# y kept in PSUM for its two halves and its square, and inverse norms by Ln, Exp and a Newton step in place of powers

## What was changed

y is written back into the PSUM bank psO in place of SBUF: the high half, the square and the low half read it there, and the next mix product waits for the low half (y_low) before it overwrites the bank. The low half now waits for the square, and in every slot the accumulation comes ahead of it on VectorE. The four powers of the norms become: clamp the squares (GpSimd), Ln and Exp with scale -0.5 (ScalarE, at the end of slot 1 ahead of the decays' exponentials), and one Newton step in four small GpSimd operations, which stand in the place of the powers in the list of pieces. The products of the next but one key head are loaded earlier, once the solve no longer reads them, and the clamp moves to the end of the period before.

```diff
@@ -66,6 +66,8 @@
         step_tmp = sb("step_tmp", [P, NV * T * T // 4])
         beta_k_scale = step_tmp[:, 0:NV * T].rearrange("p (v t) -> p v t", v=NV)
         inv_norm = sb("inv_norm", [P, 2, T])
+        norm_sq = sb("norm_sq", [P, 2, T])
+        norm_tmp = sb("norm_tmp", [P, 2, T])
         gk = sb("gk", [P, 2, NV, T])
         beta_out_scale = gk[:, 1]
         ident = sb("ident", [P, P])
@@ -92,7 +94,6 @@
         up_0 = qkT[:, 0, 0, :]
         vtok = sb("vtok", [P, CH])
         gateT = sb("gateT", [P, CH])
-        yT = qkT[:, 1, 1, :]
         conv_half = sb("conv_half", [P, CH])
         ysq = sb("ysq", [P, CH])
         ms = sb("ms", [P, 2, QC])
@@ -108,6 +109,7 @@
         psRv = psR[:, 0:QC * RW].rearrange("p (q c) -> p q c", c=RW)
         ps_sums = psR[:, QC * RW:QC * RW + QC]
         psQ = psS
+        yT = psO[:, :]
         psWv = psW[:, :].rearrange("p (q o) -> p q o", o=HID)
 
 
@@ -136,7 +138,9 @@
         y_high, y_low, wo_ready = map(sem, ("y_high", "y_low", "wo_ready"))
         o_mm, y_ready, y_sq, out_mm, ms_ready, rstd_ready, acc_done = map(sem, (
             "o_mm", "y_ready", "y_sq", "out_mm", "ms_ready", "rstd_ready", "acc_done"))
-        sum_mm, ld_mix_end, wo_split, taps_set = map(sem, ("sum_mm", "ld_mix_end", "wo_split", "taps_set"))
+        sum_mm, ld_mix_end, wo_split, taps_set, norms_set, root_ln, root_set = map(sem, (
+            "sum_mm", "ld_mix_end", "wo_split", "taps_set", "norms_set", "root_ln", "root_set"))
+        scales_set = sem("scales_set")
         ld_ffn, had_mm, had_ev, had_add, w2_ready, w_high, w_low, lora_high, lora_low, msk = map(sem, (
             "ld_ffn", "had_mm", "had_ev", "had_add", "w2_ready", "w_high", "w_low", "lora_high",
             "lora_low", "msk"))
@@ -191,11 +195,12 @@
 
         STEPS = T - 1
         EXP_SLOT = 1
-        N_POW = 4
+        N_ROOT = 4
         BEFORE_CAUSE = -1000.0
         FIRST_SPLIT = 18
 
-        BEFORE_STEPS = 1 + N_POW + 2 + 2 + 2 + 2 + 2
+        PRODS_READ = 1 + N_ROOT + 2 + 2 + 2
+        BEFORE_STEPS = 1 + N_ROOT + 2 + 2 + 2 + 2 + 2
         N_PARTS = BEFORE_STEPS + 2 * STEPS + 1
 
         split_below = {0: FIRST_SPLIT}
@@ -361,10 +366,12 @@
                     load_decays(i + 2)
                 if i + 4 < NKH:
                     load_qk(i + 4)
+                if i + 2 < NKH:
+                    products((i + 2) * NCH)
+                    sp.wait_ge(solve_chain, 1 + (i + 1) * N_PARTS + PRODS_READ)
+                    load_prods(i + 2)
                 store_mix(i + 1)
                 if i + 2 < NKH:
-                    products((i + 2) * NCH)
-                    load_prods(i + 2)
                     load_betas(i + 2)
                 load_mix_parts(i + 1)
 
@@ -403,7 +410,7 @@
             pool.wait_ge(ld_const, 16 * 4)
             split(wab_hi, wab_lo, wab_in, wab_split, 1)
 
-            SLOT_NS, SPLIT_NS, POW_NS = 6200, 750, 3000
+            SLOT_NS, SPLIT_NS = 6200, 750
 
             def qk_rest(n):
 
@@ -458,19 +465,30 @@
                     pool.wait_ge(solve_chain, done[0])
 
                 def norms():
+
                     pool.wait_ge(ld_prods, (kk + 1) * 16)
                     alone(pool)
                     flat = solve[:, 0:T * RW]
                     diag = flat[:, 0:(T - 1) * (RW + 1) + 1:RW + 1]
-                    pool.tensor_scalar(inv_norm[:, 0, :], diag, 1e-24, None, ALU.max)
-                    link(pool.tensor_scalar(inv_norm[:, 1, :], prods[:, :, 2 * T], 1e-24, None, ALU.max))
-
-                def norm_powers(n):
-
+                    pool.tensor_scalar(norm_sq[:, 0, :], diag, 1e-24, None, ALU.max).then_inc(norms_set, 1)
+                    pool.tensor_scalar(norm_sq[:, 1, :], prods[:, :, 2 * T], 1e-24, None, ALU.max).then_inc(norms_set, 1)
+                    done[0] += 1
+
+                def root(n):
+
+                    sq, tmp, inv = norm_sq[:, :, :], norm_tmp[:, :, :], inv_norm[:, :, :]
+                    if n == 0:
+                        pool.wait_ge(root_set, kk + 1)
+                        pool.tensor_tensor(tmp, inv, inv, ALU.mult).then_inc(solve_chain, 2)
+                        done[0] += 1
+                        return
                     after()
-                    w = 2 * T // N_POW
-                    iv = inv_norm[:, :, :].rearrange("p a t -> p (a t)")[:, n * w:(n + 1) * w]
-                    link(pool.tensor_tensor(iv, iv, half[:, 0:w], ALU.pow))
+                    if n == 1:
+                        link(pool.tensor_tensor(tmp, tmp, sq, ALU.mult))
+                    elif n == 2:
+                        link(pool.tensor_scalar(tmp, tmp, -0.5, 1.5, ALU.mult, ALU.add))
+                    else:
+                        link(pool.tensor_tensor(inv, inv, tmp, ALU.mult))
 
                 def scale_q(h):
 
@@ -486,7 +504,10 @@
                     after()
                     link(pool.tensor_tensor(beta_out_scale, beta_out_scale, inv_k, ALU.mult))
                     after()
-                    link(pool.tensor_tensor(beta_k_scale, beta_out_scale, inv_k, ALU.mult))
+                    done[0] += 1
+                    pool.tensor_tensor(beta_k_scale, beta_out_scale, inv_k, ALU.mult).then_inc(solve_chain, 1)
+                    pool.wait_ge(solve_chain, done[0])
+                    pool.sem_inc(scales_set, 1)
 
                 def decay_q(h):
                     after()
@@ -537,7 +558,7 @@
 
                 ns = (2200, 1250)
                 return ([(norms, 750)]
-                        + [(lambda n=n: norm_powers(n), POW_NS) for n in range(N_POW)]
+                        + [(lambda n=n: root(n), 300) for n in range(N_ROOT)]
                         + [(lambda h=h: scale_q(h), ns[h] * 3 // 5) for h in range(2)]
                         + [(lambda f=f, h=h: f(h), ns[h]) for f in (decay_q, decay_k) for h in range(2)]
                         + [(scales, 750)]
@@ -579,22 +600,24 @@
 
             differences(0)
             qk_rest(1)
-            first_parts = solve_parts(0, 1)
-            for n, (piece, _) in enumerate(first_parts):
+            parts_of = [solve_parts(kk, 1 + kk * N_PARTS) for kk in range(NKH)]
+            for n, (piece, _) in enumerate(parts_of[0]):
                 if n == BEFORE_STEPS - 1:
                     qk_rest(2)
                     vz_rest(0)
                 piece()
             differences(1)
+            parts_of[1][0][0]()
 
             def period(i, n_qk, n_before):
 
                 first, last = isinstance(i, int) and i == 0, isinstance(i, int) and i == NKH - 1
                 parts, splits_ = [], []
                 if not last:
-                    parts = solve_parts(i + 1, i * N_PARTS + (1 + N_PARTS))
-                    if not (isinstance(i, int) and i == NKH - 2):
-                        parts += [(lambda: subtract_decays(i + 2), 3000), (lambda: mask_decays(i + 2), 1900)]
+                    parts = parts_of[i + 1][1:]
+                    if i < NKH - 2:
+                        parts += [(lambda: subtract_decays(i + 2), 3000), (lambda: mask_decays(i + 2), 1900),
+                                  parts_of[i + 2][0]]
                 else:
                     splits_ = list(splits)
                 for j in range(NU):
@@ -790,7 +813,7 @@
 
             def apply_mix(u, v, c):
                 pe.wait_ge(v_tok, u + 1 + 1)
-                pe.wait_ge(y_ready, u + 1)
+                pe.wait_ge(y_low, u + 1)
                 for q in range(QC):
                     m0 = v * (NQUAD * P) + c + q * P
                     mm = pe.matmul(psO[:, q * P:(q + 1) * P], vtok[:, q * P:(q + 1) * P],
@@ -1127,6 +1150,15 @@
                 act.activation(wo_hi[:, v, :], wo_in[:, v * HID:(v + 1) * HID], ACT.Copy,
                                scale=nw[:, 0:1]).then_inc(wo_split, 1)
 
+            def norm_root(kk):
+
+                act.wait_ge(norms_set, 2 * kk + 2)
+                if kk:
+                    act.wait_ge(scales_set, kk)
+                act.activation(inv_norm[:, :, :], norm_sq[:, :, :], ACT.Ln).then_inc(root_ln, 1)
+                act.wait_ge(root_ln, kk + 1)
+                act.activation(inv_norm[:, :, :], inv_norm[:, :, :], ACT.Exp, scale=-0.5).then_inc(root_set, 1)
+
             def decay_exp(kk):
                 act.wait_ge(diff_ready, kk + 1)
                 for h in range(2):
@@ -1167,6 +1199,7 @@
                         for a in {13: (0,), 14: (1, 2), 15: (3,)}.get(j, ()):
                             vz_high_quarter(i + 1, a)
                     if j == EXP_SLOT and not last:
+                        norm_root(i + 1)
                         decay_exp(i + 1)
                         act.activation(small[0:1, 7:8], small[0:1, 5:6], ACT.Silu)
                     if j == 0 and not first:
@@ -1179,6 +1212,7 @@
             stage1(0, NCH, True)
             qk_high(1)
             act.activation(b_rows, b_rows, ACT.Sigmoid).then_inc(betas_act, 1)
+            norm_root(0)
             decay_exp(0)
             act.wait_ge(gate_mm, NCH)
```

(6 more changed lines are left out.)

## The computation

```python
q = _l2norm(q)                       # a / max(sqrt(sum(a*a)), 1e-12)
kk = _l2norm(kk)
def step(state, inp):
    q_t, k_t, v_t, b_t, d_t = inp
    state = state * d_t[..., None, None]
    Sk = jnp.einsum('bhi,bhij->bhj', k_t, state)
    delta = (v_t - Sk) * b_t[..., None]
    state = state + jnp.einsum('bhi,bhj->bhij', k_t, delta)
    o = jnp.einsum('bhi,bhij->bhj', q_t, state)
    return (state, o)
...
y = o * jax.nn.silu(zz)
y = y * jax.lax.rsqrt(jnp.mean(y * y, axis=-1, keepdims=True) + 1e-06) * norm_w
out = jnp.einsum('btv,ov->bto', y.reshape(B, T, VDIM), W_out)
```

## Where the time went without the edit

| what | value |
|---|---|
| time, median of 3 runs | 2643.01 us (2641.95 to 2644.24) |
| profiled execution: its time, and its span | 2642.55 us, 2640.8 us |
| busy PE, DVE, POOL, ACT | 2452.9 (93%), 2042.2 (77%), 1900.3 (72%), 1398.1 (53%) us |
| L473 POOL powers of the norms, x64 | 188.2 us, 2940 ns each |
| L577 POOL rstd, x256 | 259.8 us, 1015 ns each |
| L1317 DVE low half of y, x256 | 270.9 us, 1058 ns each; idle before 168.4 us, for the high half |
| L1311 DVE accumulation, x1024 | 422.5 us, 473 ns each |
| L487, L489 POOL products of 128x64, x16 each | 324 and 323 ns each |
| L999 ACT table load for the one Ln of the prologue | 1283 ns |

### Profiler output for the unedited kernel

One profiled execution on the slowest core, in us unless ns is written; L12 is line 12 of the kernel. 1 busy time (PEld: TensorE's weight loads), 2 busy tenths in 40 slices (PEclk: granted clock), 3 DMA queues, 4 the chain that ended last, 5 costly groups with the idle time before them and its releaser, 6 DMA issues.

```text
span 2640.8 us, 71463 instructions
## 1 busy us (share of the span) xinstructions
PE 2452.9 (93%) x29120; PEld 2048.7 (78%) x29120; DVE 2042.2 (77%) x3293; ACT 1398.1 (53%) x2774; POOL 1900.3 (72%) x1831
## 2 busy tenths in 40 slices
PE   5584999999999999999999999999999989899998
PEld 4463888888888888888888888888887778788887
DVE  2676898989898989898989898989898768642221
ACT  2763565656565656565656565656564535432232
POOL 2287979797979797979797979797979891432322
PEclk9787999999999999999999999999999999999999
DMA  3232020202020202020202020202020202000000
GB/s 111 72 91 64 14 71 14 71 14 71 14 71 14 71 14 71 14 71 14 71 14 71 14 71 14 71 14 71 10 71 8 62 17 75 1 9 16 8 16 16
DMA packets 244637, 110.12 MB, mean 42 GB/s; under 512 B 220080, under 2 KB 233136, under 8 KB 239792
## 3 DMA queue, kind: packets, MB, share of 16 engines
q1 hardware_dynamic: 176608, 88.31, 12.6%
q10 hardware_dynamic: 67584, 17.05, 2.8%
q0 software_dynamic: 144, 0.52, 0.1%
HBM read 65.74 MB, written 40.11 MB: 40 GB/s over the span
## 4 chain that ended last, share of the span: by engine, by line
DVE 38%; issue 22%; PE 17%; POOL 14%; ACT 8%; DMA 1%; SPq 0%; POOLq 0%; ACTq 0%; DVEq 0%
DVE conv L1280 13%; DVE acc L1311 10%; DVE conv_half L1280 10%; ACT y_halves L1092 4%; DVE qkT L1305 4%; POOL solve L233 4%; POOL step_tmp L231 3%; PE psB L684 3%; POOL mixbuf L663 3%; PE psA L684 3%; PE psW L806 2%; PE psS L684 2%; PE psO L796 2%; POOL rstd L577 1%; PE psW L880 1%
## 5 line engine op out<-in xcount | busy, mean ns | idle before, releaser
L1280 DVE SCALAR_TENSOR_TENSOR conv<-psA,taps_v,conv 128x496 f32<-128x496 f32 (+2 forms) x768 | 548.1, 714 | 24.3 <-ACT conv L1063 6.3
L233 POOL TENSOR_TENSOR solve<-solve,step_tmp 128x62 f32<-128x62 f32 (+17 forms) x496 | 460.2, 928 | 38.9
L1280 DVE SCALAR_TENSOR_TENSOR conv_half<-psS,taps_qk,conv_half 128x496 f32<-128x496 f32 (+2 forms) x648 | 463.2, 715 | 15.2
L231 POOL TENSOR_TENSOR step_tmp<-solve 128x62 f32<-128x62 f32 (+17 forms) x496 | 438.5, 884 | 29.4
L1077 ACT ACTIVATE qkT<-conv_half 128x512 f32<-128x512 f32 x216 | 136.4, 632 | 600.2 <-DVE conv_half L1280 600.2
L577 POOL TENSOR_TENSOR rstd<-ms,half 128x4 f32<-128x4 f32 x256 | 259.8, 1015 | 267.6 <-ACT ms L1098 267.4
L1311 DVE SCALAR_TENSOR_TENSOR acc<-psW,rstd,acc 128x256 f32<-128x256 f32 x1024 | 422.5, 473 | 36.9 <-POOL rstd L577 32.5
L806 PE MATMUL psW<-wo_hi,y_halves 128*128 128x256 f32 x2048 | 399.1, 293 | 23.7 <-DVE acc L1311 13.4
L1317 DVE TENSOR_TENSOR y_halves<-qkT,y_halves 128x512 fp32r<-128x512 f32 x256 | 270.9, 1058 | 168.4 <-ACT y_halves L1092 168.3
L806 PEld LDWEIGHTS psW<-wo_hi,y_halves 128*128 128x128 f32 x2048 | 314.5, 190 | 30.0 <-DVE acc L1311 16.6
L796 PE MATMUL psO<-mixbuf,vtok 128*128 128x128 f32 x2048 | 297.2, 288 | 40.1 <-DMA mixbuf<-mix_d 33.8
(11 more groups left out here) (258 smaller groups left out, 5596.3 us busy)
## 6 DMA issues: line engine op xcount, KB each, us to landing
prods_d<-rows ACTq DMA_DIRECT2D x128, 130.0 KB, 3.0
solve<-prods_d SPq DMA_DIRECT2D x16, 1040.0 KB, 7.2
mix_d<-solve SPq DMA_DIRECT2D x16, 1024.0 KB, 4.8
mixbuf<-mix_d SPq DMA_DIRECT2D x128, 112.0 KB, 3.3
wvz_in<-in_w_vz SPq DMA_DIRECT2D x16, 516.0 KB, 4.0
wqk_in<-in_w_qk SPq DMA_DIRECT2D x16, 260.0 KB, 2.7
solve<-in_x SPq DMA_DIRECT2D x8, 512.0 KB, 4.6
wo_in<-in_w_o SPq DMA_DIRECT2D x16, 256.0 KB, 5.2
```

Source lines behind the costliest of these rows:

```text
L231: return (lambda: eng.tensor_tensor(tmp, dec[:, vs, 0:r, r].unsqueeze(3).broadcast_to([P, heads, r, n]), mix[:, vs, r, r:T].unsqueeze(2).b ...
L233: lambda: eng.tensor_tensor(rows_, rows_, tmp, ALU.subtract))
L1280: return dve.scalar_tensor_tensor(d, s, w[:, TAPS - 1 - j:TAPS - j], d, ALU.mult, ALU.add)
```

## Forecast, written ahead of the run

The prediction took TensorE to set the pace in the steady loop, VectorE a close second. It summed -60 + 75 + 5 = +20 us and forecast 2662 us, range 2605 to 2705.

## Timing with the edit

New time over old: 1.0226, so slower.

The changed kernel takes 2701.59 us (median of 4 runs, 2701.33 to 2705.05) against 2642.48 us before: a ratio of 1.0226, 95% interval 1.0209 to 1.0244, so 59 us slower. The profiled execution has a span of 2699.7 us.

What follows compares the result with a forecast made beforehand.

Steps and rivals of the forecast that it cites:

- The y part gives back what TensorE lost to late VectorE work, 60 us.: Steady loop: TensorE regains most of its waits for VectorE, 53 us at the q/k bank and 16.6 for the accumulator.
- TensorE waits about 5 us a period for the held rstd, 15 times: 75 us.: Period's start: rstd follows Newton steps that wait for ScalarE; low half lands near 1045, mix product stood at 1039.96.
- One reading in the chain: Period's start, slot 2: VectorE's accumulation, 1.65 us, was said to be now ahead of the low half, 0.7 us.
- The wait of GpSimd is the only cost of the norms in the loop: In the loop the sum charged the norms only with TensorE's wait at period starts, 75 us.
- ScalarE's wait for the first norms, ahead of the loop, adds perhaps 5 us.: Before the loop: ScalarE waits for the first norms, perhaps 5 us added once.
- It ends faster if Ln and Exp share one table load and GpSimd runs quicker.: Period's start: wait falls to about 2.5 us, gain stays, time about 2620 us; faster by over 0.2% had chance 0.35.

## Afterwards

### Why the prediction had the direction and the mechanism but a third of the size

The main cause: in every period (the work on one key head, 16 slots) GpSimd's pieces at the head now wait for ScalarE's Ln and Exp of the norms, and the next rstd, the scale that VectorE's accumulation needs, stands behind them in GpSimd's order. The accumulation waits 9 us for it and the low half of y, behind the accumulation, comes late, so TensorE stands idle for 5.6 us at the mix product of slot 2 and then runs 2.4 us longer at half its clock. With GpSimd's slot 0 emptied of these pieces, and nothing else changed, the kernel took 2618.05 us in place of 2701.59: 83.5 us of the loss.

The two parts of the change pull apart. The y part alone (y kept in PSUM) took 2570.57 us against 2642.13 before (71.6 us faster), the norm part alone (Ln, Exp and Newton step in place of the powers) 2761.80 us (119.7 us slower). A period takes 126.10 us with the y part alone and 134.28 with both parts, 8.2 us more, and the wait and the slow stretch in the trace come to 8.3. On top of the y part the norms cost 2701.6 - 2570.6 = 131 us, and three runs take that apart: 83.5 us for the held rstd, 38.1 us more for one table load on ScalarE (copies in place of Ln and Exp, with slot 0 empty: 2579.99 us), and 8.4 us ahead of the loop (powers put back for the first head: 2693.24 us). The three make 130 us.

What is left of the norm part then neither costs nor gains: with slot 0 empty and copies in place of Ln and Exp a period takes 126.31 us, against 126.10 with the powers, although the 188.2 us of powers are gone from GpSimd. The loop had not been waiting for the powers, so taking them from GpSimd brought nothing.

Point by point:

- *The y part gives back what TensorE lost to late VectorE work, 60 us.* The mechanism was right and the term small by 12 us. With this part alone TensorE was busy for 129.91 of 130 us, where it had been 127.27, and the waits of its weight loads for VectorE at the q/k bank, 53.0 us before, were gone. The prediction spread these 53.0 us, and 16.6 of waiting for the accumulation, over 1800 us; but the 53.0 all fall between 500 and 2000 us, which makes 4.6 us a period (an estimate), and the 16.6 all behind 2000 us, at the loop's end. A period fell by 5.0 us, from 131.14 to 126.10. The mean low half fell from 1058 to 680 ns. In the kernel before, one low half took 0.69 us while GpSimd waited, another 0.69 us alongside one of GpSimd's powers, and one alongside GpSimd's products of the decays 2.43 us. The Trainium skill ("SBUF — State Buffer", Who interferes with whom) has a VectorE instruction with two SBUF inputs contend with GpSimd instructions that read SBUF, and one with a single SBUF input, outside the two-port modes, not; the trace agrees in that all 256 low halves took 676 to 693 ns once y lay in PSUM, and the 0.69 us alongside a power shows that not every GpSimd operation cost the old form time. GpSimd's solve steps became shorter too, 928 to 891 ns and 884 to 824 ns.

- *TensorE waits about 5 us a period for the held rstd, 15 times: 75 us.* This is the step that failed, by its size. The chain was as told (two table loads, two activations, Newton steps, the scaling of q, the decay of q, rstd, accumulation, low half), and the wait came to 5.59 us. But the sum stopped where the wait ends and put the matmuls behind it at full speed. Behind it the granted clock stood at 0.50, and the stretch up to the next v projection took 5.16 us in place of 2.41. That makes 8.3 us a period, or 125 us for 15, and not 75; the slow stretch is 41 us of the 50 that were missing. One reading in the chain was wrong without harm: the accumulation is not "now" ahead of the low half in slot 2, it stood there before the change too (1035.13 and 1036.69 us), and the norm part alone, which keeps the old order, has the same wait.

- *The wait of GpSimd is the only cost of the norms in the loop* (implied by the sum). Nothing was said of ScalarE's own lateness. It hid behind the longer wait: with rstd in time the mix product still waited 1.55 us for the transposed v that ScalarE copies out of PSUM and ran slow, and taking one table load from ScalarE returned 2.56 us a period. The 83.5 us for the held rstd are thus less than 125, since what lies beneath that wait remains when it goes.

- *ScalarE's wait for the first norms, ahead of the loop, adds perhaps 5 us.* It was 8.65 us of standing still, and the kernel with the powers put back for the first head alone was 8.4 us faster.

- *It ends faster if Ln and Exp share one table load and GpSimd runs quicker.* GpSimd did run quicker (1.97 and 3.46 us for the scaling and the decay of q, after 2.00 and 3.87 before), but the load was not shared. The trace shows 16 loads of 1283 ns at the Ln and 16 at the Exp. The Trainium skill ("ScalarE: Activation LUTs", Table sets: the hidden batching unit) counts one load for an ln followed by an exp, as one set holds both; here there were two, and the measurement decides.

With the terms that the runs gave, the sum is -71.6 + 83.5 + 38.1 + 8.4 = +58 us, and +59 us was measured; the prediction had -60 + 75 + 5 = +20 us. Both its large terms were too small, the gain by 12 us and the cost in the loop by 47; the direction held because the cost was the larger of the two in both sums.

### What to carry to other kernels

Work that is moved to an idle engine is cheap only where nobody waits for the answer: follow the first consumer down its own program order, and ask what stands behind it there, not only how long it is busy. Price a wait of TensorE by the wait and by the slow matmuls behind it, read as the time to the same instruction in an undisturbed slot. Time the parts of a change apart before keeping it: here one part was worth 72 us and the other took 131 on top of it.

### What the runs showed of the hardware that was not expected

After 5.6 us of idle TensorE came back at a granted clock of 0.50 (1.2 GHz), with 2.04 us for a mix product that takes 1.16 us at full clock. A wait of 1.55 us in the kernel with GpSimd's slot 0 emptied was followed by a slow stretch too. The granted clock was still 1.00 while TensorE waited (1035.00 to 1036.45 us), fell while the mix product ran, and was 0.60 on average from 1036 to 1040 us:

```profile
1036.00:1040.00 4.00, 3.55 (x18) 3.55 (x19) 3.89 (x7) 1.40 (x5) 4.00 (x3) 0.60 0.44 87
```

An Ln followed directly by an Exp took a table load each, 1283 ns both times, in every period.
